# The third pair's y before the first convolution, and half of the first z in float32r passes

## The edit

The third pair's y product moves from between the halves of the first pair's z (third step) to the end of the first step's products, behind the second pair's y. Its x goes to a buffer of its own (`x_third`, the storage of wk0), its weights come straight from the aggregate in SBUF, and its bias rows, k product and addition on VectorE move too. SyncE takes the bias rows' store and the loads behind it over from ScalarE; half of the aggregate's first store goes behind the first regroup. The second pair's k product is whole on GpSimd. In the first z, part 1 stays one f32 product of 264 columns; part 0 becomes high by high, low by high and high by low, with the query and route products between. c_hi and c_lo of the first pair, and a_lo of all pieces for part 0, are made before it. In the last pair, the turn of z is put between the last low products of the output ahead of it, and its first output goes to bank ps_c[1].

```diff
@@ -166,6 +166,7 @@
...
                    r_sb[:].rearrange("p h d -> p (h d)")[:, 0:S * NK].rearrange("p (s k) -> p s k", k=NK)]
+        x_third = wk0[:].rearrange("p f s k -> p (f s k)").rearrange("p (h d) -> p h d", h=H)
         agg_sb = [c_sb[:].rearrange("p q m -> p (q m)"), o_sb[:].rearrange("p j c -> p (j c)")]
...
@@ -362,8 +377,8 @@
...
-            def agg_store(form, dram):
-                for c in range(CH):
+            def agg_store(form, dram, chunks):
+                for c in chunks:
                     sp.dma_start(dram[:, c * CW:(c + 1) * CW],
...
@@ -380,10 +395,20 @@
...
                          ).then_inc(vb_in, 16)
+            sp.wait_ge(bias_sb_rdy, 1)
+            sp.dma_start(bias_d, bias_sb[:].rearrange("b k s -> b (k s)")).then_inc(bias_out, 16)
+            sp.wait_ge(bias_out, 16)
+            bias_first(1, 0)
+            bias_first(0, 1)
+            sp.wait_ge(bm_rdy, 2)
+            bias_first(2, 0)
             sp.wait_ge(zeros, 1)
...
             agg_pair(0, wt_sb, wt_in)
-            agg_store(0, agg_t)
+            for j in range(2):
+                sp.dma_start(wt_sb[0][j * S:(j + 1) * S, j * S:(j + 1) * S],
+                             agg_sb[0][4 + j:P:B, :]).then_inc(wt_in[0], 16)
+            agg_store(0, agg_t, range(2))
             def step(a, c, f):
...
@@ -393,15 +418,15 @@
...
                     regroup(c)
+                    agg_store(0, agg_t, range(2, CH))
                     sp.wait_ge(agg_rdy[1], 2)
                     agg_pair(1, wn_sb, wn_in)
-                    sp.wait_ge(scratch_out[0], CH * 16)
-                    load_weights(nxt, 0)
-                    load_pair(nxt)
-                    load_bias(nxt, 0)
-                    agg_store(1, agg_n)
+                    bias_first(1, 1)
+                    agg_store(1, agg_n, range(CH))
                 elif nxt is not None:
                     load_bias(nxt, 0)
+                if is_second(c):
+                    sp.wait_ge(scratch_out[0], CH * 16)
                 if c is not None and not is_first(c):
...
@@ -512,20 +537,27 @@
...
                         wait(pool, y_rdy, n * 2 + 1 + j)
-                        bind(4 * j, 2 if is_second(pair) and j else 4).then_inc(k_rdy, 1)
+                        bind(4 * j, 4).then_inc(k_rdy, 1)
             def a_low(i):
...
                 pool.wait_ge(a_hi_rdy, i + 1)
-                nc.gpsimd.tensor_tensor(a_lo[:, qs], a_raw[:, qs], a_hi[:, qs].bitcast(F32),
+                nc.gpsimd.tensor_tensor(a_lo[:, qs, ZW:], a_raw[:, qs, ZW:], a_hi[:, qs, ZW:].bitcast(F32),
                                         ALU.subtract).then_inc(a_lo_pool, 1)
+            def conv_low_first(j):
+                pool.wait_ge(chi0_rdy, j + 1)
+                toks = slice(j * S, (j + 1) * S)
+                nc.gpsimd.tensor_tensor(c_lo[:, :, toks], c_sb[:, :, toks], c_hi[:, :, toks].bitcast(F32),
+                                        ALU.subtract).then_inc(clo0_rdy, 1)
             def x_low(pair):
...
                 wait(pool, ax_mm, n * 2 - 2)
-                nc.gpsimd.tensor_tensor(x_lo[par][:], x_sb[par][:], x_hi[par][:].bitcast(F32),
+                nc.gpsimd.tensor_tensor(x_lo[par][:], x_of(pair)[:], x_hi[par][:].bitcast(F32),
                                         ALU.subtract).then_inc(xlo_rdy, 1)
             def conv_low(pair):
...
@@ -545,8 +577,11 @@
...
                     a_low(1)
+                    bind_k((1, 0))
+                    conv_low_first(0)
+                    conv_low_first(1)
                 if is_first(f):
-                    pool.wait_ge(gate_rdy, 1)
+                    pool.wait_ge(c_step, 5)
                 if a is not None and not is_first(a) and not is_second(a):
...
@@ -598,6 +633,12 @@
...
+            def conv_high_first(j):
+                act.wait_ge(c_rdy, j + 1)
+                toks = slice(j * S, (j + 1) * S)
+                nc.scalar.activation(c_hi[:, :, toks], c_sb[:, :, toks], ACT.Copy).then_inc(chi0_rdy, 1)
             def agg_out(form, j):
...
-            def bias_load(b, k):
-                act.dma_start(bias_bc[b][:, :, k, :],
-                              bias_d[2 * b:2 * b + 2, k * S:(k + 1) * S].rearrange("(a b) s -> a b s", a=1)
-                              .to_broadcast([P, 2, S])).then_inc((bias_in, cbias_in)[k][b], 16)
+            def x_third_load():
+                act.wait_ge(wk_step, 2)
+                act.wait_ge(x_in[0], 16)
+                act.dma_start(x_third.rearrange("p h d -> p (h d)"), x[2 * P:3 * P, :]).then_inc(x_in[0], 16)
+            def regroup_rest(pair):
+                act.wait_ge(x1_rdy, 4)
+                act.wait_ge(c_mm, 2)
+                for g in range(1, G):
+                    lo = S + g * GC
+                    act.dma_start(xg[:, 1, g, 0:M + 1],
+                                  x1_sb[pair[1]][lo:lo + GC, :, 0:M + 1]).then_inc(xg_in[G + g], 16)
             def query_out(pair):
...
@@ -708,19 +754,22 @@
...
                 if is_first(a):
-                    bind_k_last_head(a)
+                    bind_k_last_head()
                     bias_rows()
...
                     regroup_second(c)
-                    bind_k_last_head(a)
                 if f is not None:
                     query_out(f)
+                if is_first(f):
+                    regroup_rest(c)
+                if f is not None:
                     router_exp(f)
...
                 if is_first(a):
+                    x_third_load()
                     agg_out(0, 0)
...
@@ -737,16 +786,14 @@
...
                     act.dma_start(wt_sb[1][0:S, 0:S], agg_sb[0][2:P:B, :]).then_inc(wt_in[1], 16)
-                    act.wait_ge(bias_out, 16)
-                    bias_load(1, 0)
-                    bias_load(0, 1)
-                    bias_load(1, 1)
                     agg_out(1, 0)
...
                     b_load(1)
+                    conv_high_first(0)
                     a_high(2)
+                    conv_high_first(1)
                     a_high(3)
...
@@ -831,10 +878,11 @@
...
-            def a_low(i):
+            def a_low(part, i):
                 qs = slice(i * Q // PIECES, (i + 1) * Q // PIECES)
+                cols = slice(part * ZW, (part + 1) * ZW)
                 dve.wait_ge(a_hi_rdy, i + 1)
-                nc.vector.tensor_tensor(a_lo[:, qs], a_raw[:, qs], a_hi[:, qs].bitcast(F32),
+                nc.vector.tensor_tensor(a_lo[:, qs, cols], a_raw[:, qs, cols], a_hi[:, qs, cols].bitcast(F32),
                                         ALU.subtract).then_inc(a_lo_rdy, 1)
             def b_low(i):
...
@@ -953,9 +1001,12 @@
...
                     dve.wait_ge(wt_in[1], 32)
+                    dve.wait_ge(wt_in[0], 32)
                     dve.wait_ge(scratch_out[0], CH * 16)
                 elif is_second(pair):
-                    dve.wait_ge(z_mm, 2)
+                    dve.wait_ge(z_mm, 1)
+                    dve.wait_ge(chi0_rdy, 2)
+                    dve.wait_ge(clo0_rdy, 2)
                 else:
...
@@ -1040,12 +1092,14 @@
...
                 if is_first(f):
-                    a_low(2)
-                    a_low(3)
+                    for i in range(PIECES):
+                        a_low(0, i)
+                    a_low(1, 2)
+                    a_low(1, 3)
                 if a is not None and not is_first(a) and not is_second(a):
...
                     bias_mask(a, 1)
-                if a is not None:
+                if a is not None and not is_third(a):
                     y_out(a)
...
@@ -1059,6 +1113,8 @@
...
                     masked(a)
+                if is_second(a):
+                    y_out((1, 0))
                 if c is not None:
...
@@ -1167,7 +1223,7 @@
...
                     else:
-                        wait(pe, r_rdy, n * 4 - 2 + 2 * j)
+                        wait(pe, r_rdy, (2 if is_third(pair) else n * 4 - 2) + 2 * j)
                     for k in range(4):
...
@@ -1214,6 +1266,8 @@
...
                 wait(pe, m_rdy, n * 2 + 2)
+                if is_second(pair):
+                    pe.wait_ge(y_rdy, 6)
                 passes = ((m_hi, x_hi[par]), (m_hi, x_lo[par]), (m_lo, x_hi[par]))
...
@@ -1256,15 +1310,28 @@
...
-            def z_first(part):
+            def z_first():
                 pe.wait_ge(c_rdy, 2)
-                cols = slice(part * ZW, (part + 1) * ZW)
                 for q in range(Q):
                     pe.wait_ge(a_in[q * PIECES // Q], 16)
-                    last = nc.tensor.matmul(z_banks((0, 0))[part][:, 0:ZW], c_sb[:, q, :], a_raw[:, q, cols],
+                    last = nc.tensor.matmul(z_banks((0, 0))[1][:, 0:ZW], c_sb[:, q, :], a_raw[:, q, ZW:],
                                             start=(q == 0), stop=(q == Q - 1))
+                last.then_inc(z_mm, 1)
+                pe.wait_ge(chi0_rdy, 2)
+                pe.wait_ge(a_hi_rdy, PIECES)
+                bank = z_banks((0, 0))[0][:, 0:ZW]
+                for q in range(Q):
```

(72 more changed lines are left out.)

## What the kernel has to compute

```python
# x (32, 64, 1024) f32, cond_128 (32, 128)
# 1: a mix of 8 weights for each of the 32 samples, then attention within a sample
agg_w = einsum('bk,koi->boi', att, weight)        # att: softmax of a small MLP of cond_128
y = einsum('boi,bih->boh', agg_w, x) + agg_b[:, :, None]
Q, K, V = y * q_bind, y * k_bind, y * v_bind      # 4 heads of 256
attn = where(causal, sigmoid(4 * Q @ K.T * scale), 0)
x = x + attn @ V
# 2: grouped 9-tap convolution along the 1024, then a routed low-rank FFN
c = conv1d(x, weight2, groups=4, pad=4) + ctx + bias
top_vals, top_idx = top_k((c @ Wq.T) @ keys.T, 16) # of 64 experts
gate = one_hot_sum(top_idx, softmax(top_vals))
z = (c @ A.T).reshape(..., 64, 8) * gate[..., None]
x = x + z.reshape(..., 512) @ B.T * 2
```

## The kernel as it stood

| | |
|---|---|
| time, median of 3 | 357.08 us (357.05 to 357.4) |
| profiled execution, its own time | 355.63 us |
| its span | 353.9 us |
| PE busy | 345.1 us, 98% |
| DVE busy | 229.7 us, 65% |
| POOL busy | 113.0 us, 32% |
| ACT busy | 85.1 us, 24% |
| chain that ended last | PE 93%, DVE 4%, DMA 1%, issue 1%, ACT 1% |
| DMA | 35.87 MB, mean 101 GB/s |

### Its profile

The page is one execution under the profiler, slowest core; times in us unless marked ns, Lnnn a source line. Parts: engine busy times, 40 slices in busy tenths (PEclk is TensorE's granted clock), DMA queues, the critical chain, the costliest instruction groups (busy, mean ns, idle before and its releaser), DMA issues.

```text
span 353.9 us, 8069 instructions
## 1 busy us (share of the span) xinstructions
PE 345.1 (98%) x2811; PEld 320.4 (91%) x2811; DVE 229.7 (65%) x634; ACT 85.1 (24%) x171; POOL 113.0 (32%) x85
## 2 busy tenths in 40 slices
PE   7979999999999999999999999999999999999996
PEld 6769889999899999989899998989999898999885
DVE  5877897856566584756658475665847565674542
ACT  5325270302213040221304022130402213030110
POOL 4335406133242403324240332424132242411100
PEclk9999999999999999999999999999999999999999
DMA  6956654425152432515252251424224142503202
GB/s 228 366 151 199 146 186 103 95 72 110 59 102 72 111 86 80 117 37 102 69 116 81 81 115 52 88 72 113 82 87 107 65 81 85 95 1 86 35 30 91
DMA packets 41343, 35.87 MB, mean 101 GB/s; under 512 B 16424, under 2 KB 33392, under 8 KB 41328
## 3 DMA queue, kind: packets, MB, share of 16 engines
q1 hardware_dynamic: 38524, 30.40, 33.6%
q10 hardware_dynamic: 2804, 5.28, 4.5%
HBM read 17.68 MB, written 9.46 MB: 77 GB/s over the span
## 4 chain that ended last, share of the span: by engine, by line
PE 93%; DVE 4%; DMA 1%; issue 1%; ACT 1%; POOL 0%; ACTq 0%; DVEq 0%; POOLq 0%
PE ps_c L1240 16%; PE ps_y L1177 8%; PE ps_z L1304 8%; PE ps_z L1305 8%; PE ps_z L1313 7%; PE ps_z L1360 7%; PE ps_z L1359 7%; PE ps_z L1364 7%; PE ps_y L1223 6%; PE ps_s L1199 4%; PE ps_z L1266 2%; PE ps_s L1210 2%; PE ps_t L1321 2%; DMA xg<-x_sb 1%; PE ps_t L1256 1%
## 5 line engine op out<-in xcount | busy, mean ns | idle before, releaser
L534 POOL TENSOR_TENSOR c_lo<-c_sb,c_hi 128x1024 fp32r<-128x1024 f32 x15 | 36.0, 2401 | 130.3 <-ACT c_hi L705 120.6
L1240 PE MATMUL ps_c<-toep_sb,xg 128*128 128x128 f32 x512 | 63.9, 278 | 0.3 <-DMA xg<-x_sb 0.3
L1240 PEld LDWEIGHTS ps_c<-toep_sb,xg 128*128 128x128 f32 x512 | 59.7, 191 | 1.4 <-DMA xg<-x_sb 0.4
L1304 PE MATMUL ps_z<-a_hi,c_hi 128*128 128x264 f32 x224 | 60.0, 300 | 0.0
L503 POOL TENSOR_TENSOR kT<-yT,qk 128x512 f32<-128x512 f32 (+1 forms) x32 | 31.8, 1015 | 84.0 <-DVE yT L854 84.0
L1305 PE MATMUL ps_z<-a_lo,c_hi 128*128 128x264 f32 x224 | 56.6, 283 | 0.0
L1033 DVE TENSOR_TENSOR o_sb<-ps_z,x_sb 128x512 f32<-128x512 f32 x31 | 21.4, 692 | 51.1 <-PE ps_z L1364 48.7
L1359 PE MATMUL ps_z<-b_hi,zt_hi 128*128 128x512 f32 x112 | 43.7, 390 | 0.0
L1360 PE MATMUL ps_z<-b_lo,zt_hi 128*128 128x512 f32 x112 | 43.7, 390 | 0.0
L1305 PEld LDWEIGHTS ps_z<-a_lo,c_hi 128*128 128x128 f32 x224 | 42.3, 189 | 0.0
L1304 PEld LDWEIGHTS ps_z<-a_hi,c_hi 128*128 128x128 f32 x224 | 42.2, 188 | 0.0
(11 more groups left out here) (186 smaller groups left out, 565.7 us busy)
## 6 DMA issues: line engine op xcount, KB each, us to landing
x_sb<-in_x SPq DMA_DIRECT2D x16, 512.0 KB, 3.5
xg<-x_sb SPq DMA_DIRECT2D x124, 64.5 KB, 2.5
out<-o_sb SPq DMA_DIRECT2D x31, 256.0 KB, 2.0
a_raw<-in_a_t ACTq DMA_DIRECT2D x4, 528.0 KB, 5.8
b_raw<-in_b_t ACTq DMA_DIRECT2D x4, 512.0 KB, 6.5
bias_bc<-bias_d SPq DMA_DIRECT2D x28, 64.0 KB, 3.2
wk<-in_pair_w SPq DMA_DIRECT2D x2, 256.0 KB, 4.2
toep_sb<-in_toep ACTq DMA_DIRECT2D x1, 512.0 KB, 4.1
```

The lines of the kernel that those rows point to most:

```text
L534: nc.gpsimd.tensor_tensor(c_lo[:], c_sb[:], c_hi[:].bitcast(F32), ALU.subtract).then_inc(clo_rdy, 1)
L1240: last = nc.tensor.matmul(ps_c[j][:, g * P:(g + 1) * P], xg[:, j, g, k:k + M], toep_sb[:, g, k, :], start=(k == 0), stop=(k == 1))
L1304: nc.tensor.matmul(bank, c_hi[:, q, :], a_hi[:, q, cols], start=(q == 0), stop=False)
```

## Forecast, written ahead of the run

TensorE was taken to bound nearly the whole program. The y move and passes, only partly let through by VectorE's chain, gave 0.7 us and the end 0.4 us: 1.1 us less, 356.0 us, range 354.6 to 357.6.

## Timing with the edit

New time over old: 1.0096, so slower.

The changed kernel takes 360.23 us (median of 18, 357.45 to 363.71) against 356.98 us before (median of 18, 355.54 to 357.51). The ratio is 1.0096, 95% interval 1.0076 to 1.0116: it is slower, by 3.25 us in the medians, which is clear of the noise though under 2%. Ratios here are estimated from the single executions, without those more than 1.5% above the fastest of their kernel (one of these 18), and are not quotients of the medians. One number stands out beside the time: TensorE's mean granted clock, recorded for each execution.

A forecast was written before the change was run, and what follows sets the result against it.

The forecast's parts named there:

- The third pair's y in the gap of 1.9 us: Opening, before the second pair's scores: moving 1.78 us of TensorE work there gains 0.3 us, as the regroup issues later.
- The clock: TensorE's granted clock: the prediction names no such term and gives it no time.
- The float32r passes: Second half of the first z: 3.62 us in f32 becomes three float32r passes of 2.94 us, 0.7 us less.
- VectorE's chain to attnT: Before the third m product: a_lo 1.2 us more, third y's addition gone, attnT 0.4 us; chain ends near 44.2 us.
- The end: Last pair: z's turn between low products and no wait of the last output for o_sb; about 0.4 us less.
- The strongest way to slower: Regroup and stores over 2 us later; VectorE's chain holds first z and third m product: 358.2 us; slower overall 0.13.

The follow-up runs named there:

- the second wait filled: Changed kernel plus nine products of the ones tile ahead of the third pair's m product, during TensorE's wait for attnT; 359.06 us, ratio 1.0064 to the kernel before.

## Looking back

### Why the prediction was wrong

The forecast was 1.1 us less, 356.0 us. The kernel took 3.25 us more, 360.23 us.

**The main cause.** Moving the bias store and its loads into SyncE's queue put the second pair's weight block behind them. It was issued at 22.26 us instead of 18.56 us; TensorE stood still for 2.55 us before the second pair's y product; and after that idle time it was granted 0.50 of its clock, so that the y's sixteen matmuls took 3.65 instead of about 2 us. With that block alone put ahead of the bias loads, and nothing else changed, the kernel took 356.49 us: 3.74 us less, the whole loss. With the block left late and the wait filled with idle products, it took 357.76 us, at full clock in every execution. So of the 3.74 us, 2.47 us (360.23 less 357.76) hang on the idle time through the clock, and 1.27 us (357.76 less 356.49) on the late weights themselves. The loss is not the queue's alone: with the block left late, the second half of the first z put back in f32 took 2.2 us off as well (358.04 us), as told below.

**The third pair's y in the gap of 1.9 us: failed, and this is the step that turned the sign.** The prediction said that the y would fill the gap before the second pair's scores and lose most of its 1.78 us because the regroup is issued 1 to 2 us later, a gain of 0.3 us. The regroup was 3.4 us later (25.69 against 22.33 us) and the convolution did not wait for it. What I overlooked is what else stood behind the same loads: I counted "two weight blocks" as work that delays the regroup, and did not ask which one TensorE waits for first, nor that the loads ahead of it must wait for a store to land, at about 19.4 us. The gap was not filled; it moved in front of the second pair's y, 2.55 us long. The move put back to the queue's better order gains nothing either: 356.49 us against 356.96 us before, a ratio of 0.9999 (0.9981 to 1.0018), since waits of 0.96 us ahead of the third pair's y and of 0.69 us for the second m product's weights appear. At full clock it is 356.4 against 356.0 us.

**The clock: a term put at nothing without a reason.** In the kernel before, the gap of 1.9 us was followed by no fall in the profiled execution, and I took the page's row of nines for a property of the kernel. Later executions of it say otherwise: of 19, eleven were at 1.0 (355.43 to 356.17 us) and eight at 0.995 (357.02 to 357.58 us). Of the changed kernel's 18, three were at 1.0. The Trainium skill, "TensorE: Matmul & The Clock Gate", section "What's actually happening", says that a monitor sets the array's clock from how busy the engine has been recently, at half or full rate. The rows agree: only 0.50 and 1.00 stand in stretches without a change, and filling the idle time brought full clock in seven of seven executions.

**The float32r passes, 3.62 us to 2.94 us, 0.7 us less: right in direction, mis-sized.** Three passes with the query and route products took 3.59 us, the f32 half with them 3.99 us, in two kernels that differ only in this half and the work that serves it: 0.4 us. I multiplied a row of eight low-by-high products in a long float32r stretch (0.98 us); here the three groups of eight took 1.19, 1.07 and 1.16 us.

**VectorE's chain to attnT, 44.2 us: failed.** attnT is the masked score tile that the third m product waits for. The prediction had a_lo growing by 1.2 us (it grew by 1.37), the third y's addition leaving, and attnT shrinking by 1.0 us (1.43 to 0.41), so a shorter chain. The chain was as long as before: from the start of the second residual to the end of attnT 10.8 us (37.93 to 48.74) against 10.9 us (33.63 to 44.52). The missing term is the residual, 2.64 instead of 1.30 us, while GpSimd made c_lo. TensorE, with less to do in the stage, waited 2.2 us for attnT. The Trainium skill, "SBUF — State Buffer", section "Who interferes with whom", says that VectorE and GpSimd share one port pair, which is locked exclusively, and that a VectorE instruction with two SBUF inputs contends with a GpSimd instruction that reads SBUF. The rows agree: in the kernel before, attnT took 1.43 us and ended 0.29 us after GpSimd's x_lo (44.23 us), after the change it took 0.41 us with GpSimd idle; the residual's slow half ended 0.56 us after c_lo. Over the traces the residual follows the time that GpSimd works beside it: 1.3 us with none, 1.62 us with 0.5 us of it, 1.82 us with 0.7 us, 1.96 us with 0.8 us, 2.45 us with 1.9 us, 2.64 us with 2.1 us. The 2.45 us were measured in the kernel with the y moved and z in f32, where it is the third pair's k product that stands there and not c_lo. So it is GpSimd's work in this place, and not c_lo alone, that the prediction lacked.

**The passes' worth in all: no gain, by two comparisons.** The passes without the y move, but with the new order in the last pair, took 356.27 us, a ratio of 1.0003 (0.998 to 1.0025) to the kernel before. With the y move and the block put ahead, the kernel took 356.49 us with the passes and 356.45 us without. But with the block left late the kernel without the passes took 358.04 us, 2.2 us less than with them. The traces account for about 1.5 us: from the start of the second residual to the third m product it takes 10.95 us with the passes and 9.40 us without, as a_lo takes 3.79 instead of 2.41 us and TensorE waits for the end of VectorE's chain (2.2 us against 0.2 us). With the block put ahead the two are 10.14 and 9.40 us; there the residual takes 1.82 instead of 2.64 us. The rest is clock: at 0.995 the kernel with the passes has 358.63 to 359.99 us, but half of its executions had 0.990 or less, and none of those without. Why they lose more clock is open: a longer half-clock stretch in the opening was seen once, a second fall never.

**The end, 0.4 us: failed.** From the start of the output product ahead of the last to the end of the span it takes 12.7 us after the change (345.78 to 358.5) as before (341.25 to 353.9). The wait for o_sb, 0.35 us, became one for zt_hi, which ScalarE makes of the turned z, 0.53 us.

**The strongest way to slower** named the regroup and the stores behind it, with 358.2 us. The side was right; the waiting transfer was another. The regroup came over 2 us later, as that case assumed, but neither the convolution nor VectorE's addition after it stood idle for it, and about two thirds of the loss was the clock.

### What to carry to other kernels

When DMAs are moved to another queue, write down for every transfer behind them when it was issued before, and who waits for it first; a load that must wait for a store to land holds all of them. A gap in a TensorE-bound kernel can cost more than the wait: here late weights cost about 1.3 us as such and 2.5 us more through the clock, in the median. A saving on one engine counts only where no other engine's chain ends later: the passes' 0.4 us went into the wait for attnT. Look at the mean granted clock of every execution, since a profile at 1.0 says nothing of the executions beside it.

### What the runs showed of the hardware

- The two levels of time in the kernel before, near 356 and near 357.3 us, go with a mean granted clock of 1.0 and of 0.995. One profiled execution showed only the first. Which of its gaps leads to the second was not traced.
- The stretch at half clock around one and the same wait had different lengths and beginnings: in the changed kernel it ran from 24.6 to 28.0 us and began just after the wait of 2.55 us; in another execution, of nearly the same kernel, it ran from 23.2 to 30.0 us and began within the wait of 2.9 us. TensorE was busy from the end of each wait on.
- The changed kernel's levels of time go in steps of 1.4 to 1.7 us (medians of 357.75, 359.15, 360.84 and 362.21 us at 1.000, 0.995, 0.990 and 0.986). In the 3.4 us at half clock that the trace at 0.995 shows, 1.7 us of full-speed work is lost, which is of the size of one step. From the mean clocks (twice the missing share of a span of about 360 us) I estimate about 7 us at half clock in an execution at 0.990 and 10 us in one at 0.986.
- Two kernels whose profiles show waits of 1.5 and 1.7 us for attnT and none over 1.1 us in the opening kept 0.999 or 1.0 in sixteen of seventeen executions. Two whose profiles show 2.55 and 3.0 us in the opening fell below that in 15 of 18 and in 6 of 6; with 2.9 us there, and the second wait filled, it was 6 of 10. But shorter waits did not exclude a fall: with 1.9 us at the longest it was 8 of 19 and 12 of 24 (the kernel before) and 2 of 10 (the passes alone), with 1.2 us 2 of 10 (the block ahead and z in f32). Only one execution of each was traced, so the waits of the others may differ.
- VectorE's residual (two SBUF inputs) took 1.3 us with GpSimd idle and up to 2.64 us with GpSimd's work on SBUF tiles beside it. The step ahead of it (r_sb, with one input from PSUM) took 1.66 us in every trace, also where GpSimd worked beside all of it.
- Float32r groups of eight matmuls of 264 columns took 1.07 to 1.19 us between products of other kinds, and 0.98 us in a long stretch of their own kind.
